# Finer steps at the end of a mixture-of-experts kernel: the last batch's rows loaded in three parts, two of them beside the last tiles

### What is the reference?

```python
def _L0_gnn_ref(x, adj, W_t, b_t, W_h, theta):
    norm = jnp.power(jnp.sum(adj, axis=-1) + 1e-06, -0.5)[..., None]
    f_hom = jnp.einsum('bnd,de->bne', x, theta) * norm
    f_hom = jnp.einsum('bnm,bmd->bnd', adj, f_hom) * norm
    f_het = jnp.einsum('bnd,de->bne', x, W_h)
    gate = jax.nn.sigmoid(jnp.einsum('bnd,de->bne', x, W_t) + b_t)
    return jax.nn.elu(gate * f_hom + (1.0 - gate) * f_het)

def _L0_ffn_ref(x, Wg, bg, W1, b1, W2, b2):        # E = 8 experts, K = 2, H = 512
    topk_scores, topk_idx = jax.lax.top_k(jnp.einsum('bsd,ed->bse', x, Wg) + bg, K)
    topk_probs = jax.nn.softmax(topk_scores, axis=-1)
    combine = jnp.sum(topk_probs[..., None] * jax.nn.one_hot(topk_idx, E), axis=-2)
    out = jnp.zeros_like(x)
    for e in range(E):
        h = jax.nn.relu(jnp.einsum('bsd,hd->bsh', x, W1[e]) + b1[e])
        out = out + combine[..., e:e + 1] * (jnp.einsum('bsh,dh->bsd', h, W2[e]) + b2[e])
    return out

x = x + _L0_gnn_ref(_layernorm(x), adj, ...)
x = x + _L0_ffn_ref(_layernorm(x), ...)
```

### What was edited?

The last batch becomes three parts by token position within a partition: positions 0 to 3, 4 and 5, and 6 and 7. The second tile list gets a level for each part in place of one for the batch, so that 127, 131 and 135 returned tiles complete them. TensorE counts rows per expert at each of the three ends (4 + 6 + 8 matmuls in place of 8), `next_row` gets three entries for the batch, and the list's arithmetic goes over six levels of eight experts in place of four. SyncE waits for 127 tiles and issues both loads of the first part, then for 131 tiles and both of the second, then for all 135 and one load of the third; ScalarE's queue issues the other. Before, each queue waited for all 135 and loaded one of the two choices in two halves. The store of the batch before the last no longer waits for the last batch's loads, and the last batch is added and stored in three parts in place of two.

```diff
-    LEVELS = B - B0 + 1
+    PARTS = (0, T // 2, 3 * T // 4, T)
+    NP = len(PARTS) - 1
+    LEVELS = B - B0 + NP
+    PART_TILES = [K * (N * (B - 1) + P * z) // P + NE - 1 for z in PARTS[1:]]
...
-        def all_returned(eng):
+        def tiles_returned(eng, tiles):
             for s in range(R):
-                eng.wait_ge(returned[s], 16 * (TURNS if s < LAST else TURNS - 1))
-
-        def load_last(eng, k, h):
-            half = slice(h * TD // 2, (h + 1) * TD // 2)
-            eng.dma_start(y_in[:, 3, k, half], expert_out_kb[k, B - 1, :, half]).then_inc(y_last_loaded[k][h], 16)
+                eng.wait_ge(returned[s], 16 * ((tiles - s + R - 1) // R))
+
+        def part_of_last(n):
+            return slice(PARTS[n] * D, PARTS[n + 1] * D)
+
+        def load_last(eng, k, n):
+            eng.dma_start(y_in[:, 3, k, part_of_last(n)], expert_out_kb[k, B - 1, :, part_of_last(n)]
+                          ).then_inc(y_last_loaded[k][n], 16)
...
-            all_returned(sp)
-            for h in range(2):
-                load_last(sp, 0, h)
+            for n in range(NP):
+                tiles_returned(sp, PART_TILES[n])
+                load_last(sp, 0, n)
+                if n < NP - 1:
+                    load_last(sp, 1, n)
...
-                for t in range(T):
-                    m = pe.matmul(total_ps, ones_bf[:, :], picked[:, t, :], start=(t == 0), stop=(t == T - 1),
-                                  skip_group_check=True)
+                for n in range(len(ends)):
+                    for t in range(ends[n]):
+                        m = pe.matmul(total_ps[:, n * NE:(n + 1) * NE], ones_bf[:, :], picked[:, t, :],
+                                      start=(t == 0), stop=(t == ends[n] - 1), skip_group_check=True)
...
             store(B - 3)
-            all_returned(act)
-            for h in range(2):
-                load_last(act, 1, h)
-
-            for k in range(K):
-                act.wait_ge(y_last_loaded[k][1], 16)
+            tiles_returned(act, TILES)
+            load_last(act, 1, NP - 1)
             store(B - 2)
-            for h in range(2):
-                half = slice(h * TD // 2, (h + 1) * TD // 2)
-                act.wait_ge(out_ready, B + h)
-                act.dma_start(out[B - 1, :, half], x1[:, (B - 1) * TD:B * TD][:, half]).then_inc(stored, 16)
-            act.wait_ge(stored, 16 * (B + 1))
+            for n in range(NP):
+                act.wait_ge(out_ready, B + n)
+                act.dma_start(out[B - 1, :, part_of_last(n)], x1[:, (B - 1) * TD:B * TD][:, part_of_last(n)]
+                              ).then_inc(stored, 16)
+            act.wait_ge(stored, 16 * (B - 1 + NP))
...
-                dve.tensor_tensor(next_row[:, cols((b + 1) * NE, NE)], now, total_ps, ALU.add)
+                dve.tensor_tensor(next_row[:, cols((b + 1) * NE, parts * NE)].rearrange("p (n e) -> p n e", e=NE),
+                                  now.rearrange("p (o e) -> p o e", o=1).broadcast_to((P, parts, NE)),
+                                  total_ps.rearrange("p (n e) -> p n e", e=NE), ALU.add)
...
-                    end(dve.tensor_tensor(upto_tile[:, :], next_row[:, B0 * NE:(B + 1) * NE], region[:, :],
+                    end(dve.tensor_tensor(upto_tile[:, :], next_row[:, B0 * NE:(B0 + LEVELS) * NE], region[:, :],
                                           ALU.subtract))
...
-            for h in range(2):
-                at = slice(h * TD // 2, (h + 1) * TD // 2)
+            for n in range(NP):
+                at = part_of_last(n)
                 xb = x1[:, (B - 1) * TD:B * TD][:, at]
                 fresh()
                 for k in range(K):
-                    dve.wait_ge(y_last_loaded[k][h], 16)
+                    dve.wait_ge(y_last_loaded[k][n], 16)
```

More of the change, by code:

```diff
@@ L60, in build @@
     REST = TILES - FULL
-    LEVELS = B - B0 + 1
+    PARTS = (0, T // 2, 3 * T // 4, T)
+    NP = len(PARTS) - 1
+    LEVELS = B - B0 + NP
+    PART_TILES = [K * (N * (B - 1) + P * z) // P + NE - 1 for z in PARTS[1:]]
+    assert PART_TILES[-1] == TILES
     SEG = LEVELS * NE
@@ L139, in build @@
         slot = sb("slot", [P, 2, K, T], I32)
-        next_row = sb("next_row", [P, (B + 1) * NE])
+        next_row = sb("next_row", [P, (B + NP) * NE])
         pad_rows = sb("pad_rows", [P, NE, ROW])
@@ L205, in build @@
         entry_ps = last_ps[0:1, 288:288 + 3 * FULL]
-        last_rank_ps, last_total_ps = last_ps[:, 128:128 + T * NE], last_ps[:, 256:256 + NE]
+        last_rank_ps, last_total_ps = last_ps[:, 128:128 + T * NE], last_ps[:, 256:256 + NP * NE]
         s_const = sem("s_const")
@@ L253, in build @@
         y_late_loaded = sem("y_late_loaded")
-        y_last_loaded = [[sem(f"y_last_loaded{k}_{h}") for h in range(2)] for k in range(K)]
+        y_last_loaded = [[sem(f"y_last_loaded{k}_{n}") for n in range(NP)] for k in range(K)]
         out_ready = sem("out_ready")
@@ L588, in last_router, with ranks @@
                 m.then_inc(gated, 1)
-            def ranks(b, rank_ps=rank_ps, total_ps=total_ps):
+            def ranks(b, rank_ps=rank_ps, total_ps=total_ps, ends=(T,)):
                 pe.wait_ge(picked_ready, b + 1)
@@ L822, in beside @@
                 if tau == 20:
-                    ranks(B - 1, last_rank_ps, last_total_ps)
+                    ranks(B - 1, last_rank_ps, last_total_ps, PARTS[1:])
                 if tau == 25 + REST_PARTS:
@@ L1276, in choose, with place_rows @@
                 choose_ids(b, par, r)
-            def place_rows(b, par, rank_ps=rank_ps, total_ps=total_ps):
+            def place_rows(b, par, rank_ps=rank_ps, total_ps=total_ps, parts=1):
                 fresh()
@@ L1362, in rest_table @@
                     dve.wait_ge(slots_ready, B)
-                    dve.tensor_copy(pad_at[:, :], next_row[:, B * NE:(B + 1) * NE]).then_inc(pad_at_ready, 1)
-                    end(dve.tensor_tensor(upto_tile[:, :], next_row[:, B0 * NE:(B + 1) * NE], region[:, :],
+                    dve.tensor_copy(pad_at[:, :], next_row[:, (B + NP - 1) * NE:(B + NP) * NE]).then_inc(pad_at_ready, 1)
+                    end(dve.tensor_tensor(upto_tile[:, :], next_row[:, B0 * NE:(B0 + LEVELS) * NE], region[:, :],
                                           ALU.subtract))
@@ L1561, in beside @@
                 if tau == 22:
-                    place_rows(b, 1, last_rank_ps, last_total_ps)
+                    place_rows(b, 1, last_rank_ps, last_total_ps, NP)
                 if 24 <= tau < 26 + REST_PARTS:
```

### What does the profiler show before the change?

One profiled execution on the slowest core, in us unless ns is written; L12 is line 12 of the kernel. 1 busy time (PEld: TensorE's weight loads), 2 busy tenths in 40 slices (PEclk: granted clock), 3 DMA queues, 4 the chain that ended last, 5 costly groups with the idle time before them and its releaser, 6 DMA issues.

```text
span 497.4 us, 15168 instructions
## 1 busy us (share of the span) xinstructions
PE 472.8 (95%) x4261; PEld 428.8 (86%) x4262; DVE 338.6 (68%) x1518; ACT 267.1 (54%) x806; POOL 265.6 (53%) x293
## 2 busy tenths in 40 slices
PE   4999999999999999989999999999999999999970
PEld 2479787878797878989999999999999999999970
DVE  4447797979797978977676765545555547777693
ACT  2524464647474746556575655555555555556540
POOL 3000007575757666577677777776554554554550
PEclk9999999999999999999999999999999999999995
DMA  8967599998878672497878887887777789889975
GB/s 312 420 262 270 197 322 345 374 359 300 282 276 284 246 257 71 112 287 194 245 193 256 240 226 220 239 251 222 214 205 209 213 282 299 291 291 309 323 291 216
DMA packets 70494, 129.42 MB, mean 260 GB/s; under 512 B 10432, under 2 KB 38080, under 8 KB 66224
## 3 DMA queue, kind: packets, MB, share of 16 engines
q1 hardware_dynamic: 58368, 105.71, 66.6%
q0 software_dynamic: 8416, 17.38, 9.6%
q10 hardware_dynamic: 3664, 5.77, 3.2%
HBM read 97.87 MB, written 22.56 MB: 242 GB/s over the span
## 4 chain that ended last, share of the span: by engine, by line
PE 83%; DVE 6%; DMA 5%; issue 3%; POOL 1%; SPq 1%; ACT 0%; DVEq 0%; POOLq 0%; ACTq 0%
PE bank L792 22%; PE bank L806 22%; PE bank L647 19%; PE bank L634 8%; PE bank L612 6%; PE bank L782 3%; PE bank L561 1%; DMA expert_out<-adj_sb 1%; DMA x_t_sb<-in_x_t 1%; POOL expert_out L532 1%; DMA adj_sb<-routed 1%; DMA adj_sb<-expert_out 1%; PE bank L671 1%; PE bank L569 1%; DVE top_at L1239 0%
## 5 line engine op out<-in xcount | busy, mean ns | idle before, releaser
L510 POOL DMA_INDIRECT routed<-payload,slot x128 | 131.3, 1025 | 129.1 <-DVE slot L1288 87.5
L532 POOL DMA_INDIRECT expert_out<-adj_sb x135 | 130.4, 966 | 89.7 <-ACT adj_sb L929 62.6
L792 PE MATMUL bank<-w_sb,adj_sb 128*128 x1080 | 143.7, 276 | 0.2
L806 PE MATMUL bank<-adj_sb 128*128 128x128 f32 x1080 | 142.7, 275 | 0.0
L792 PEld LDWEIGHTS bank<-w_sb,adj_sb 128*128 128x128 f32 x1080 | 131.3, 192 | 1.6 <-issue 1.0
L806 PEld LDWEIGHTS bank<-adj_sb 128*128 128x128 f32 x1080 | 131.4, 192 | 0.0
L647 PEld LDWEIGHTS bank<-proj_sb,adj_sb 128*128 128x128 f32 x960 | 115.6, 192 | 14.9 <-issue 2.9
L647 PE MATMUL bank<-proj_sb,adj_sb 128*128 128x128 f32 x960 | 119.1, 276 | 0.2 <-DVE proj_sb L1174 0.2
L1509 DVE TENSOR_SCALAR adj_sb<-bank,adj_sb 128x128 f32<-128x128 f32 x270 | 82.3, 347 | 54.0 <-PE bank L806 53.0
L929 ACT ACTIVATE adj_sb<-adj_sb 128x128 f32<-128x128 f32 x135 | 54.2, 402 | 108.8 <-DVE adj_sb L1498 106.8
L935 ACT ACTIVATE adj_sb<-bank,adj_sb 128x128 f32<-128x128 f32 x270 | 82.1, 353 | 0.2 <-PE bank L806 0.2
(11 more groups left out here) (139 smaller groups left out, 366.6 us busy)
## 6 DMA issues: line engine op xcount, KB each, us to landing
adj_sb<-in_w1b_t SPq DMA_DIRECT2D x135, 258.0 KB
adj_sb<-in_adj_t SPq DMA_DIRECT2D x32, 1024.0 KB, 6.9
adj_sb<-routed SPq DMA_DIRECT2D x135, 65.0 KB
adj_sb<-expert_out SPq DMA_DIRECT2D x14, 512.0 KB, 5.9
x<-in_x SPq DMA_DIRECT2D x8, 512.0 KB, 6.5
x_t_sb<-in_x_t SPq DMA_DIRECT2D x8, 512.0 KB, 6.5
x<-z_sb SPq DMA_DIRECT2D x8, 512.0 KB
out<-x ACTq DMA_DIRECT2D x7, 512.0 KB, 4.2
```

What stands on the lines that cost most here:

```text
L510: pool.indirect_dma_start(routed[:, :], bass.IndirectOffsetOnAxis(ap=slot[:, par, k, t:t + 1], axis=0), payload[:, par, k, t, :], None).th ...
L532: pool.indirect_dma_start(expert_out[:, :], bass.IndirectOffsetOnAxis(ap=dest[:, s:s + 1], axis=0), y_out[:, s, :], None).then_inc(returne ...
L792: m = pe.matmul(bank[6 + (c + 1) % 2][:, 0:D], h_t[:, (c + 1) % 2, j * P:(j + 1) * P], w2_sb[:, cols(col + j * D, D)], start=(j == 0), sto ...
L806: m = pe.matmul(bank[2 * (c % 2) + half][:, j * P:(j + 1) * P], w1[:, (c + 1) % R, n * P:(n + 1) * P], rt_t[:, (c + 1) % 2, :], start=True ...
```

### How fast was the old version?

| | us |
|---|---|
| median of 3 runs | 498.68 (498.62 to 499.0) |
| the profiled execution: time | 499.24 |
| the profiled execution: span | 497.4 |
| TensorE matmul busy | 472.8 (95%) |
| VectorE busy | 338.6 (68%) |
| ScalarE busy | 267.1 (54%) |
| GpSimd busy | 265.6 (53%) |
| mean granted TensorE clock | 0.989 of full speed |

### What was expected?

TensorE bounds the kernel up to the last tile, then a chain of transfers nothing overlaps. Tail -2.1 us, matmuls +0.4, table work +0.1: net -1.6 to -2.1, giving 496.8 us, between 495.3 and 498.6.

### Did it help?

New time over old: 0.9976, so close to no change.

| | kernel before | changed kernel |
|---|---|---|
| median | 500.04 us (498.62 to 501.91, 20 runs) | 498.90 us (496.74 to 500.5, 20 runs) |
| ratio to before | | 0.9976 (0.9966 to 0.9986) |
| profiled execution: time, span | 499.24, 497.4 us | 496.74, 495.0 us |

The change saves 0.24% (0.14 to 0.34%), about 1.2 us. The first three runs of the kernel before had a median of 498.68 us; its 20 runs have one of 500.04. The profiled execution of the changed kernel is the fastest of its 20, so the pair of traces shows 2.4 us of span where the medians differ by 1.1.

What follows compares the result with a forecast made beforehand.

Steps and rivals of the forecast that it cites:

- The change leaves the scatter where it is: At the end of the kernel, the last scatter was taken as unchanged, released at 484.22 us and landing 3.14 us later.
- The last loads: Behind the last scatter, 128 KB on each of two queues: 3.4 us plus 0.5 for stores beside them, last adds 1.6 us earlier.
- The last adds: After the last loads, the adds of the last part were to take 0.85 instead of 1.39 us, gaining 0.5 us.
- The adds of the early parts: Adds of 2 x 0.69 and an estimated 2 x 0.42 us fit between 486.73 us and the last landing.
- The last store: At the end, the half-sized store ends some 0.3 us quicker than 2.5 us but queues behind the others: 0 gained.
- The list: Before the last tiles, ten more matmuls on the path cost 0.4 us, and longer table work on VectorE 0.1.
- the table work: Longer work on VectorE, beside tiles bound by TensorE, was to add 0.1 us.
- The way to the other side: 1.5 MB loaded beside the last tiles delays scatters and last send by over 2 us, bunched stores the last: 500 us.

Runs made afterwards that it cites:

- list alone: Changed kernel's counts, six levels and longer table work, with the last batch loaded, added and stored in halves as in the kernel before: 501.14 us, ratio 1.0017.
- changed, once more: The changed kernel run again with no edit and a trace of its own: 498.51 us, ratio 0.9967 to the kernel before.
- changed, eight counts: Changed kernel with eight count matmuls instead of eighteen, each part counted alone and VectorE adding the counts: 498.16 us, ratio 0.9955 to the kernel before.

### Why the direction was right and the size and the range were wrong

All traces together. The tail is the time from the issue of the last scatter to the end of the span, the scatter's landing its first part; "TensorE" is the time from the first matmul that ranks the last batch's rows to the last tile's transposition, against the kernel before; "second part ahead" is how long before the last scatter the second part's first load was issued.

| kernel | TensorE | scatter's landing | second part ahead | tail |
|---|---|---|---|---|
| before | 0 | 3.14 | none | 13.18 |
| store freed, in the kernel before | -0.12 | 3.15 | none | 13.59 |
| list alone | +1.08 | 3.14 | none | 13.13 |
| list, all parts loaded late | +0.25 | 3.13 | none | 13.17 |
| changed, second part late | +0.43 | 3.41 | none | 11.32 |
| changed | +0.47 | 3.57 | 1.80 | 10.13 |
| changed, once more | +0.93 | 4.39 | 0.85 | 10.95 |
| changed, eight counts | +0.67 | 5.31 | 0.53 | 11.87 |

**The main cause.** The loads of the last batch that no longer stand behind the last scatter make the kernel faster: 256 KB are left behind it in place of 1 MB, and they took 3.09 to 3.13 us where the kernel before took 4.96. With the levels, the longer list and the finer parts kept and only the loads put back behind all 135 tiles, the kernel took 501.31 us and its tail was 13.17 us, as in the kernel before; with the early loads it took 498.51 us beside it, with a tail of 10.95 us. The list needed for them costs about 0.9 us: alone, with the old loads, it made 1.0017 (1.0006 to 1.0029) of the kernel before. Against the kernel with the list alone (501.14 us) the changed one (498.51) gained about 2.6 us, and less 0.9 us that is 1.7 us net beside the same runs of the kernel before; the 20 first runs put it at 1.2 us (0.7 to 1.7).

**"The change leaves the scatter where it is": wrong.** The prediction took the last scatter's 3.14 us as fixed, and so counted the early loads as free once they end before 487.5. This is the step that failed. They aren't free: the same scatter took 3.57, 4.39 and 5.31 us in the three traces with the second part loaded beside the last tiles, the longer the closer those loads came to it (1.80, 0.85 and 0.53 us ahead), and 3.13 to 3.15 us in all four traces without any early load. The second part's loads come late because the scatters that they wait for are themselves slow to land: tile 130 was sent at 477.85 and the loads that need it were issued at 483.07. With the second part loaded late and only the first early the scatter took 3.41 us, so not all of the delay need come from the second part. It is the order of these numbers that the traces show; they are single executions. All other terms of the tail together were 3.48 us shorter than before in each of the three traces, so the landing alone sets how much of that is kept: 3.05, 2.23 or 1.31 us. The Trainium skill, DMA: Bandwidth & Descriptors, "Queues, rings and completion order", says that each DMA engine takes turns between the queues that it has work for, a packet at a time; a scatter that lands later beside loads of another queue agrees with that.

**The last loads: 3.9 us counted, 3.2 measured.** (The 4.96 us that the prediction gives to the loads of the kernel before run from 487.93, the issue of the second half, and not from 487.54.) The prediction took 3.4 us for 128 KB on each queue and 0.5 us for the stores beside them. From issue to the start of the last add it was 491.79 - 488.62 = 3.17 us. The stores did cost the loads of the kernel before (5.85 us instead of 4.96 with the store freed there), where 1 MB was still to load. Here it is 256 KB; that their size is why they lose nothing that can be seen was not tested.

**The last adds: right.** 0.89 us instead of 1.41, where 0.85 had been said. The adds of the early parts fit before the last landing, as said.

**The last store: 0 counted, 0.7 gained.** It was said to queue behind the stores now bunched ahead of it. From the last add's end to the end of the span it took 2.32 us against 3.00. Two things are in this. In the kernel before, the 512 KB store of the batch before the last was issued at 492.95, just ahead of the last store; with that store freed and the last one still 256 KB it was 2.50 us, and with a last store of 128 KB as well 2.28 to 2.32 us in all five traces. So some 0.5 us is the freed store and some 0.2 us the halving. By the fit of the Trainium skill, DMA: Bandwidth & Descriptors, "Anatomy of one DMA — SWDGE (gpsimd) path", a fixed part of about 2.0 us and the bytes at 436 GB/s, half of 256 KB would save an estimated 0.3 us; the fit is one for transfers that GpSimd issues, this store is issued by ScalarE, and the traces show 0.2.

**The list: 0.5 us counted, about 0.9 measured.** Its matmuls were said to cost 0.4 us and cost 0.44: in every trace with eighteen the next tile's transposition came 0.43 to 0.47 us later behind the ranks, in the one with eight 0.00. The Trainium skill, TensorE: Matmul & The Clock Gate, "Back-to-back issue gap", gives such narrow matmuls an issue floor of about 25 ns each; the rows agree with 0.25 us for ten, and the other 0.19 us is the gap behind them. The 0.1 us for the table work was too low or beside the point: up to the last tile the five traces with eighteen matmuls stand at +0.25 to +1.08, mean 0.63. But that with eight stands at +0.67 and the two without the list 0.12 apart, so small waits differ from execution to execution by several tenths, and how much of the 0.9 us is the table's isn't settled.

**The range.** The prediction said 496.8 us, 1.9 us under a first median of 498.68 for the kernel before, a ratio of 0.996. The kernel before then proved to run at 500.04 us over 20 runs, and the changed one at 498.90, just above the upper bound of 498.6. Of the miss of 2.1 us in time 1.4 us is that shift of the base, and the rest, 0.7 us, is a gain forecast too large. Part of that is the sum itself: -2.1 for the tail and +0.5 for the list make -1.6, and the prediction took -1.9. That the measured 1.2 us lies no farther off is in part luck, as errors of both signs met: against the sum the scatter took 0.4 to 2.2 us and the list some 0.4 us, while the last loads and the last store gave 0.7 us each. The range had no room for a base whose single executions spread over 498.6 to 501.9 us.

**The way to the other side** was that the loads beside the last tiles delay the scatters and with them the last send, by over 2 us. (They are 768 KB, not the 1.5 MB that it says; all loads of the batch together are 1 MB.) A delay of that size was seen once, in the trace with a landing of 5.31 us, but it lay in the landing and not in the issue of the last scatter: the last two scatters were issued 1.42 us apart in the kernel before and 1.42 to 1.55 us in the three traces.

### What carries over to other kernels?

When a chain of small transfers ends a kernel, loading most of the last data beside the last work can pay, here about 2.6 us together with what hung on it. The freed store and the finer parts alone left the tail at 13.2 to 13.6 us, because what they gave at the last adds and the last store they took from the loads; only with the early loads was it kept. But transfers that are moved off the chain can still delay the one that is left on it. That speaks for issuing the last of them well ahead of that one or leaving it for behind it; with only the first part early the kernel took 499.17 us, a ratio of 0.9977 (0.9961 to 0.9994), which can't be told from the full change's. And where the expected gain is under half a per cent, three runs are no base: take the ratio within one job, and read the terms from several traces, not from the fastest one.

### What did the runs show of the hardware that was not expected?

- A scatter of 64 KB landed in 3.13 to 3.15 us in four traces and in 3.57, 4.39 and 5.31 us with 256 KB of loads issued 1.80, 0.85 and 0.53 us ahead of it; with only the earlier 512 KB of loads it took 3.41 us.
- Ten added matmuls of 8 columns cost 0.44 us, 0.19 of it in a gap between the eighteenth and the next tile's first that eight don't leave.
- Freeing 512 KB of stores to run beside 1 MB of loads lengthened the loads from 4.96 to 5.85 us, shortened the end behind the last add from 3.00 to 2.50 us, and left the time at 1.0002 (0.9989 to 1.0015).
